# All transposes of an attention and feed-forward layer moved from the matrix engine to transposing transfers

## The diff under test

All turns leave TensorE. The sync engine's queue issues transposing transfers from SBUF to SBUF: one of 128 x 2048 for each block of normed rows (16 + 8), and for each of the 32 chunks and groups one of 128 x 512 each for K, Q and attention's output. They stand in one queue with the loads of x and of the tables. The copies from PSUM by ScalarE and VectorE go; VectorE now reads attention's output from PSUM, takes its moments there and multiplies its rows by the norm weight, which is loaded as 128 x 512 for each group. The later loads of x and the stores of its sum move to ScalarE's queue. Buffers that the turns read come free when a transfer has landed.

```diff
--- before.py
+++ after.py
-    pT = bank("pT", 1024, BF16, 4)
     pS = bank("pS", 512, F32, 5)
     pO = bank("pO", 512, F32, 6)
-    pOT = bank("pOT", 512, BF16, 7)
-    pX = [bank(f"pX{i}", 1024, BF16, 6 + i) for i in range(2)]
...
+                e.wait_ge(s("o_copied"), 8 * g)
             e.dma_start(out=dms[:, :], in_=dm_h.ap()[g]).then_inc(s("masks_landed"), 16)
             e.dma_start(out=qds[:, :], in_=qd_h.ap()[g]).then_inc(s("masks_landed"), 16)
+            e.dma_start(out=rmss[:, :], in_=rmsr_h.ap()[g]).then_inc(s("masks_landed"), 16)
+
+        def turn_normed(tag, n, dst, tc, src):
+            e.wait_ge(s(f"{tag}_normed"), n + 1)
+            e.dma_start_transpose(out=dst[:, :].rearrange("p (k t) -> p k t", t=T)[:, :, tc * 128:(tc + 1) * 128],
+                                  in_=src[:, :]).then_inc(s(f"{tag}_placed{n % 2}"), 16)
+
+        def turn_x(n):
+            turn_normed("ln1", n, xlna if n < 8 else xln, n % 8, xn[n % 2])
+
+        def turn_qk(i):
+            g, m = i // 8, i % 8
+            if i:
+                e.wait_ge(s("scored"), i)
+                e.wait_ge(s("q_decayed"), i)
+            e.wait_ge(s("rotated"), turn_own(g, m, 0) + 1)
+            e.wait_ge(s("proj_act"), SCALAR_READ[own(g, m, 0)])
+            e.dma_start_transpose(out=qkT[:, 512:1024].rearrange("p (h t) -> p h t", h=4), in_=ktok[m % 2][:, :]
+                                  ).then_inc(s("qk_placed"), 16)
+            e.wait_ge(s("rotated"), turn_own(g, m, 1) + 1)
+            e.wait_ge(s("proj_act"), SCALAR_READ[own(g, m, 2)])
+            e.dma_start_transpose(out=qkT[:, 0:512].rearrange("p (h t) -> p h t", h=4), in_=qtok[:, :]
+                                  ).then_inc(s("qk_placed"), 16)
+
+        def turn_o(i):
+            e.wait_ge(s("o_copied"), i + 1)
+            at = i * 512
+            e.dma_start_transpose(out=OT[:, at:at + 512].rearrange("p (h t) -> p h t", h=4), in_=otok[:, :]
+                                  ).then_inc(s("o_placed"), 16)
 
         load_x(0)
         load_x(1)
         for dst, src in ((idents, id_h), (cosp, cosp_h), (sinp, sinp_h), (kds, kd_h), (r128s, r128_h),
-                         (cosm, cosm_h), (sinm, sinm_h), (rmsc, rmsc_h), (H128s, H128_h)):
+                         (cosm, cosm_h), (sinm, sinm_h), (H128s, H128_h)):
             e.dma_start(out=dst[:, :], in_=src.ap()).then_inc(s("consts_landed"), 16)
         load_tables(0)
-        for n in range(2, 16):
-            load_x(n)
-        for g in range(1, 4):
-            load_tables(g)
-
-        def load_x_again(t):
-            if t == 0:
-                e.wait_ge(s("proj_mm"), own(3, 7, 0) + 1)
-            elif t < 3:
-                e.wait_ge(s("proj_mm"), own(3, 7, 1) + 1)
-            elif t == 3:
-                e.wait_ge(s("proj_mm"), own(3, 7, 2) + 1)
-            else:
-                e.wait_ge(s(f"xp_stored{t % 4}"), 16 * (t // 4))
-                e.wait_ge(s("ln2_normed"), t - 3)
-            e.dma_start(out=xs[t % 4][:, :], in_=x_h.ap()[t * 128:(t + 1) * 128, :]).then_inc(s(f"x_again{t % 4}"), 16)
-
-        for t in range(4):
-            load_x_again(t)
+        turn_x(0)
+        load_x(2)
+        turn_x(1)
+        load_x(3)
+        for p in range(8):
+            turn_x(p + 2)
+            load_x(p + 4)
+        for g in range(4):
+            for p in range(3):
+                if g and p == 0:
+                    turn_qk(8 * g - 1)
+                    turn_o(8 * g - 2)
+                if g and p == 2:
+                    turn_o(8 * g - 1)
+                    load_tables(g)
+            for m in range(8):
+                if m >= 1:
+                    turn_qk(8 * g + m - 1)
+                if m >= 2:
+                    turn_o(8 * g + m - 2)
+                if g == 0 and m < 6:
+                    turn_x(10 + m)
+                if g == 0 and m < 4:
+                    load_x(12 + m)
+        turn_qk(31)
+        turn_o(30)
+        turn_o(31)
         for t in range(8):
-            e.wait_ge(s("proj_vec"), VECTOR_READ[outward(t, 3)])
-            e.dma_start(out=xp_hbm.ap()[t], in_=xs[t % 4][:, :]).then_inc(s(f"xp_stored{t % 4}"), 16)
-            if 1 <= t <= 4:
-                load_x_again(t + 3)
+            turn_normed("ln2", t, xln, t, xn2[t % 2])
...
-        def turn_normed(tag, n, src):
-            e.wait_ge(s(f"{tag}_normed"), n + 1)
-            for half in range(2):
-                if n:
-                    e.wait_ge(s(f"{tag}_placed"), 2 * n - 1 + half)
-                for k in range(8):
-                    t = e.transpose(pX[half][:, k * 128:(k + 1) * 128], src[:, (8 * half + k) * 128:(8 * half + k + 1) * 128],
-                                    idents[:, :])
-                t.then_inc(s(f"{tag}_turned"), 1)
-
-        def turn_qk(i):
-            g, m = i // 8, i % 8
-            e.wait_ge(s("rotated"), turn_own(g, m, 1) + 1)
-            e.wait_ge(s("proj_act"), SCALAR_READ[own(g, m, 2)])
-            if i:
-                e.wait_ge(s("qk_placed"), i)
-            for h in range(4):
-                e.transpose(pT[:, h * 128:(h + 1) * 128], qtok[:, HEAD[h]], idents[:, :])
-            for h in range(4):
-                t = e.transpose(pT[:, (4 + h) * 128:(5 + h) * 128], ktok[m % 2][:, HEAD[h]], idents[:, :])
-            t.then_inc(s("qk_turned"), 1)
-
         def score(i):
-            e.wait_ge(s("qk_placed"), i + 1)
+            e.wait_ge(s("qk_placed"), 32 * (i + 1))
...
+                e.wait_ge(s("rotated"), turn_own(g, u - 8, 0) + 1)
+                e.wait_ge(s("proj_act"), SCALAR_READ[own(g, u - 8, 0)])
...
-        turn_normed("ln1", 0, xn[0])
+        e.wait_ge(s("consts_landed"), 16 * 8)
         for g in range(4):
             for p in range(8):
                 if g == 0:
-                    e.wait_ge(s("ln1_placed"), 2 * (p + 1))
+                    e.wait_ge(s(f"ln1_placed{p % 2}"), 16 * (p // 2 + 1))
                 if p == 0:
                     e.wait_ge(s("wk_landed"), 64 * (g + 1))
                 project(ahead(g, p, 0), lambda k: xlna[:, of_chunk(k, p)], WK[g])
...
-        e.wait_ge(s("ln2_placed"), 8)
+        e.wait_ge(s("ln2_placed0"), 32)
+        e.wait_ge(s("ln2_placed1"), 32)
         e.wait_ge(s("w1_landed0"), 16)
         gate(0, 0)
         e.wait_ge(s("w3_landed0"), 16)
         e.wait_ge(s("proj_vec"), VECTOR_READ[outward(7, 2)])
         lin(0, 0)
-        turn_normed("ln2", 7, xn2[1])
-        e.wait_ge(s("ln2_placed"), 16)
+        e.wait_ge(s("ln2_placed0"), 64)
+        e.wait_ge(s("ln2_placed1"), 64)
         gate(0, 1).then_inc(s("gate_mm"), 1)
         lin(0, 1).then_inc(s("lin_mm"), 1)
...
-        def place_qk(i):
-            e.wait_ge(s("qk_turned"), i + 1)
-            if i:
-                e.wait_ge(s("scored"), i)
-                e.wait_ge(s("q_decayed"), i)
-            e.activation(out=qkT[:, :], in_=pT[:, :], func=AF.Copy).then_inc(s("qk_placed"), 1)
...
+        def load_x_again(t):
+            if t == 0:
+                e.wait_ge(s("proj_mm"), own(3, 7, 0) + 1)
+            elif t < 3:
+                e.wait_ge(s("proj_mm"), own(3, 7, 1) + 1)
+            elif t == 3:
+                e.wait_ge(s("proj_mm"), own(3, 7, 2) + 1)
+            else:
+                e.wait_ge(s(f"xp_stored{t % 4}"), 16 * (t // 4))
+                e.wait_ge(s("ln2_normed"), t - 3)
+            e.dma_start(out=xs[t % 4][:, :], in_=x_h.ap()[t * 128:(t + 1) * 128, :]).then_inc(s(f"x_again{t % 4}"), 16)
...
-                e.wait_ge(s(f"{tag}_turned"), 2 * n - 2)
+                e.wait_ge(s(f"{tag}_placed{n % 2}"), 16 * (n // 2))
...
-        def place_o(i):
+        def keep_o(i):
             g, m = i // 8, i % 8
-            at = (8 * g + m) * 512
-            e.wait_ge(s("o_turned"), i + 1)
-            e.tensor_mul(OT[:, at:at + 512].rearrange("p (h t) -> p h t", h=4), pOT[:, :].rearrange("p (h t) -> p h t", h=4),
-                         rmsc[:, 4 * g:4 * g + 4].unsqueeze(2).broadcast_to([128, 4, 128])).then_inc(s("o_placed"), 1)
-
-        def measure_o(i):
-            g, m = i // 8, i % 8
-            e.wait_ge(s("o_copied"), i + 1)
-            e.bn_stats(omom[:, 24 * m + 6 * g:24 * m + 6 * g + 6], otok[:, :]).then_inc(s("o_measured"), 1)
+            e.wait_ge(s("o_mm"), i + 1)
+            if i:
+                e.wait_ge(s("o_placed"), 16 * i)
+            e.bn_stats(omom[:, 24 * m + 6 * g:24 * m + 6 * g + 6], pO[:, :])
+            e.tensor_mul(otok[:, :], pO[:, :], rmss[:, :]).then_inc(s("o_copied"), 1)
```

More of the change, by code:

```diff
@@ L233, in build_program @@
     w2_h = nc.dram_tensor("w2_t", [4, 32, 128, 1024], F32, kind="ExternalInput")
-    rmsc_h = nc.dram_tensor("rms_cols", [128, 16], F32, kind="ExternalInput")
+    rmsr_h = nc.dram_tensor("rms_rows", [4, 128, 512], F32, kind="ExternalInput")
     cosm_h = nc.dram_tensor("cosm", [128, 256], F32, kind="ExternalInput")
@@ L286, in build_program @@
     qds = place("qds", 512, F32, 205824)
[L287 to L301, removed]
```

(118 more changed lines are left out.)

## The computation

```python
def layer(x):
    a = layernorm(x)
    q, k, v = rotary(a @ Wq), rotary(a @ Wk), a @ Wv      # per head, 128 wide
    # per chunk of 128 rows, state kv per head:
    #   out = (q * q_decay) @ kv + ((q @ k.T) * dmask) @ v
    #   kv  = r**128 * kv + (k * k_decay).T @ v
    attn = chunked_decay_attention(q, k, v)
    x = x + (rms_norm(attn) * rms_w) @ Wo
    b = layernorm(x)
    hidden = hadamard(silu(b @ W1.T) * (b @ W3.T)) / sqrt(8192)
    return x + hidden @ W2.T
```

## The kernel as it stood

| | |
|---|---|
| time, median of 3 | 2186.68 us (2186.26 to 2348.83) |
| profiled execution: time, span | 2187.87 us, 2186.2 us |
| spans of the 8 cores | 2180.0 to 2186.2 us |
| granted TensorE clock, mean of a core | 0.998 to 0.999 |
| PE busy, share of the span | 2094.7 us, 96% |
| DVE, ACT, POOL busy | 37%, 13%, 12% |
| PE busy from 60 to 220 us (group 0) | 138.75 of 160 us |
| PE busy from 220 to 560 us (groups 1 and 2) | 337.89 of 340 us |
| DMA, mean over the span | 102 GB/s |

### Profiler output for the unedited kernel

How to read it: one execution, slowest core, us unless ns; L and a number is a source line. 1 busy time by engine, 2 the same in 40 slices (tenths; PEclk the granted TensorE clock), 3 DMA queues, 4 the chain that set the end, 5 groups by cost and what they waited for, 6 DMA issues and landing times.

```text
span 2186.2 us, 28517 instructions; the slowest of 8 cores (2180.0 to 2186.2 us)
## 1 busy us (share of the span) xinstructions
PE 2094.7 (96%) x10525; PEld 993.6 (45%) x10736; DVE 819.0 (37%) x1305; ACT 288.6 (13%) x434; POOL 263.4 (12%) x476
## 2 busy tenths in 40 slices
PE   2789999999999999999999999999999989999999
PEld 0444545445455444444444444444444434444444
DVE  2555334334345441121322124422312592344432
ACT  0223112112022111111111111111111000000000
POOL 0222233233332000000000000000000000000000
PEclk9999999999999999999999999999999999999999
DMA  7535204222743445444444444444444573656572
GB/s 174 136 106 108 49 11 68 49 42 37 125 78 97 136 116 107 77 76 70 76 73 74 77 77 70 76 77 70 76 77 70 151 213 100 211 170 213 164 220 79
DMA packets 62485, 222.67 MB, mean 102 GB/s; under 512 B 7568, under 2 KB 8080, under 8 KB 58256
## 3 DMA queue, kind: packets, MB, share of 16 engines
q0 software_dynamic: 27648, 100.68, 28.3%
q1 hardware_dynamic: 25488, 103.39, 15.0%
q10 hardware_dynamic: 9216, 16.78, 3.0%
HBM read 304.70 MB, written 16.78 MB: 147 GB/s over the span
## 4 chain that ended last, share of the span: by engine, by line
PE 93%; DMA 2%; DVE 2%; issue 2%; ACT 1%; SPq 0%; DVEq 0%; ACTq 0%
PE pP L507 29%; PE pl L698 20%; PE pg L689 20%; PE p L705 19%; DMA H128s<-H 1%; PE pX L516 1%; PE pg L677 1%; PE pg L676 1%; PE pA L574 1%; ACT xlna L760 1%; DMA w2land<-w_t 1%; SPq L380 0%; DVE mom L872 0%; PE pg L653 0%; PE pl L659 0%
## 5 line engine op out<-in xcount | busy, mean ns | idle before, releaser
L689 PE MATMUL pg<-xln,wb 128*128 128x512 bf16 x1976 | 443.0, 379 | 2.1
L698 PE MATMUL pl<-xln,wb 128*128 128x512 bf16 x1976 | 443.0, 379 | 2.1
L705 PE MATMUL p<-wb,hid 128*128 128x512 bf16 x1819 | 404.0, 381 | 11.8 <-DVE xln L1072 5.6
L1083 DVE TENSOR_TENSOR htmp<-gsil,pl 128x1024 bf16<-128x1024 bf16 x64 | 78.2, 1222 | 655.7 <-PE pl L698 643.7
L689 PEld LDWEIGHTS pg<-xln,wb 128*128 128x128 bf16 x2016 | 197.3, 98 | 237.9
L698 PEld LDWEIGHTS pl<-xln,wb 128*128 128x128 bf16 x2016 | 197.3, 98 | 237.8
L705 PEld LDWEIGHTS p<-wb,hid 128*128 128x128 bf16 x1856 | 181.6, 98 | 233.0 <-issue 18.0
L849 ACT ACTIVATE gsil<-pg 128x1024 bf16<-128x1024 f32 x64 | 65.6, 1024 | 771.1 <-PE pg L689 771.1
L1071 DVE TENSOR_TENSOR wb<-w2land 128x512 bf16<-128x512 f32 x128 | 88.6, 692 | 180.8 <-PE p L705 160.3
L1053 DVE TENSOR_TENSOR hid<-hid 128x1024 bf16<-128x1024 bf16 x160 | 110.5, 691 | 9.7 <-ACT hid L841 0.2
L1054 DVE TENSOR_TENSOR hid<-hid 128x1024 bf16<-128x1024 bf16 x160 | 109.9, 687 | 0.0
(11 more groups left out here) (108 smaller groups left out, 1816.0 us busy)
## 6 DMA issues: line engine op xcount, KB each, us to landing
wb<-w_t POOLq DMA_DIRECT2D x128, 512.0 KB, 6.2
w2land<-w_t SPq DMA_DIRECT2D x128, 512.0 KB, 4.2
xland<-xa SPq DMA_DIRECT2D x8, 1024.0 KB, 12.5
xland<-x SPq DMA_DIRECT2D x8, 1024.0 KB, 6.0
xs<-x SPq DMA_DIRECT2D x8, 1024.0 KB, 8.8
xp_s<-xs SPq DMA_DIRECT2D x8, 1024.0 KB, 5.9
xlna<-wo_t POOLq DMA_DIRECT2D x8, 512.0 KB, 17.0
xln<-xp_s ACTq DMA_DIRECT2D x16, 256.0 KB, 16.4
```

What stands on the lines that cost most here:

```text
L689: mm = e.matmul(pg[par][:, HALF[half]], wb1[par][:, k * 128:(k + 1) * 128], xln[:, col(k, half)], start=(k == 0), stop=(k == 15))
L698: mm = e.matmul(pl[par][:, HALF[half]], wb3[par][:, k * 128:(k + 1) * 128], xln[:, col(k, half)], start=(k == 0), stop=(k == 15))
L705: return e.matmul(p8[tc][:, :], hid[:, hs:hs + 128], w2_tile(mblk, d, p), start=(at == 0), stop=(at == 63))
L1083: e.tensor_mul(htmp[par][:, :], gsil[par][:, :], pl[par][:, :]).then_inc(s("gated"), 1)
```

## On the chip

The edit cost 2.2% of the run time.

The changed kernel takes 2233.69 us (median of 4, 2230.22 to 2239.2) against 2186.26 us: a ratio of 1.0218, interval [1.0195, 1.024]. It is slower by some 47 us; whether by more than 2% isn't settled, since the interval reaches to both sides of 1.02. The profiled execution took 2232.02 us; its cores span 2203.0 to 2230.5 us, where those of before lay within 2180.0 to 2186.2 us, and their mean granted clock is 0.977 to 0.983, where it was 0.998.

The account below looks back on a forecast made before the run. TensorE was taken to bound the kernel where the change acts. Added waits of 84 us against 33 us removed gave +50 us, so 2235 us was predicted, range 2150 to 2350.

Parts of the forecast that it names:

- What was removed: Turns leaving TensorE: 0.67 us in each of 32 chunks, 12 us for normed rows; some 33 us saved for certain.
- The turn beside loads: All groups: 4 us turns miss their 5.6 us beside weight loads, 2 chunks of 4 us each; +30 us.
- Group 0 ahead: Group 0's chunks ahead: next x load waits behind the turn, 13.8 us a chunk instead of about 10; +30 us.
- The bare turns: Two 128 x 2048 turns, before the first projection and before the feed-forward's second half, stand bare; +14 us.
- Group 0's own chunks: Four own chunks of group 0 overfill the queue; +10 us.

## Afterwards

### Why the prediction was right, and where its sum was not

**The main cause.** The changed kernel is slower because transposing transfers meet weight loads. A turn of 128 KB goes through the DMA engines as 512 packets of 256 bytes; while a weight load is under way, these get through about one for one with its packets of 4096 bytes, some 40 in a microsecond, and a turn that lands in 2.4 us on its own takes 18 to 21 us, K's and then Q's behind it. TensorE, which was hardly ever idle in groups 1 to 3, stands still for about 14 us in the own chunks of groups 1 and 2 and 10 in those of group 3 (15.5 in group 1 on the slowest core) and comes back at half its clock for another 5 us. On the mean of the cores the own chunks of the four groups grew by 45 us, and all the rest shrank by 11. With the weight loads of two groups moved to where no turn is on the path, the stalls of these two groups were gone and the time fell from 2233.7 to 2201.6 us; with the loads cut to next to nothing it fell to 2172.4; with plain copies of the same bytes in place of the turns of K, Q and output, the wait in group 1 fell from 15.5 to 4.6 us. The Trainium skill, in "DMA: Bandwidth & Descriptors", section "Queues, rings and completion order", says that each DMA engine takes turns between the queues that have work, a packet at a time; the counts of this trace fit that (38 to 38, 39 to 41 in a microsecond), though they don't show the order on a single engine.

**What was removed.** The prediction took 33 us as certain: 0.67 us for the turns of a chunk and 0.9 us for one of normed rows. It can be seen where no turn meets a load. With the loads of groups 2 and 3 moved, or all cut, the own chunks of a group fell from 93.8 to 89.4 us and its chunks ahead by 0.9, 5.3 us for 8 chunks (0.66 each). With the normed rows alone turned by transfers the outward projection fell from 118.3 to 112.1 us, 0.89 for each of seven turns. This step was right.

**The turn beside loads.** The prediction said that a turn of 4 us fits the 5.6 us that it has, but not beside weight loads, and allowed 2 chunks of 4 us in each group, 30 us in all. The mechanism was right and the size was not: it was one stall of 13 to 15.5 us in each of groups 1 and 2, and of 17 to 20 in group 0. On the mean of the cores the own chunks of the four groups took 17.8, 16.9, 16.2 and 13.8 us longer than with the loads cut: 64.7 us, twice the term. The packet counts say why: a turn is lengthened not by a share of its bytes but by a wait for each of its packets.

**Group 0 ahead.** The prediction added 30 us, since the load of the next x would stand behind a turn of 8 us in the same queue. This step was wrong, and in its sign: the stage fell from 83.4 to 77.1 us. The turn there took 7.1 us at the median and the load of x landed in 7.3 us, not the 12.5 us of before that the sum had used, and TensorE no longer waits for ScalarE's copies between chunks (16.3 us in eight waits before). The one long wait, 15.9 us on the slowest core, was again for a turn beside a weight load.

**The bare turns.** 14 us were added for a turn ahead of the first projection and one ahead of the feed-forward part's second half. Neither shows: the first projection began at 44.2 us against 44.4 (the first turn, beside the first weight loads, was done 24 us after its issue, but TensorE had waited as long for a table of constants before), and the gate and linear part took 914.7 against 914.0.

**Group 0's own chunks.** 10 us were added because four own chunks would overfill the queue. This step was about right, though the changed kernel hides it behind the meeting with the loads. With the weight loads cut TensorE waited in just the four chunks in which a load of x stands ahead of the turns of K and Q, 1.2 to 3.0 us each and 8.0 in all on the slowest core. The stage still took 100.5 us, 6.4 less than before, since the turns themselves and the waits for VectorE's and ScalarE's copies out of PSUM (5.7 us idle before) had left it. That it grew from 106.9 to 118.3 us in the changed kernel is due to the loads.

**The sum.** +84 against -33 gave +50, and +47 was measured. What was removed and the queue in group 0's own chunks came out about as forecast. That the total fits as well is luck: 44 us were added for things that cost nothing (the load of x behind the turns in group 0's chunks ahead, and the bare turns), while the meeting with weight loads cost 65 and not 30. A last part was not foreseen: the time is that of the slowest core. The mean of the cores rose by 34.4 us and the slowest by 44.3, mainly because the outward projection, where the last K and Q are turned while x is loaded again, took 111.4 us on one core and 130.5 on another (128.4 on the slowest). With the normed rows alone turned by transfers it took 112.1 us on all eight.

**What stays open.** Why the transfers of some cores slow down so much after attention, with three queues at work, and of others not, isn't settled. That the stall of the outward projection needs a turn of K and Q on the path is shown: with these turned by TensorE it took 112.1 us on every core, with plain copies in their place 111.2 to 115.9. But it isn't the sharing one for one of the main cause: on the slowest core of the kernel with its weight loads cut, from 673 to 680 us, all three queues together started only 1 to 13 packets of data in a microsecond, where weight load and turn together start some 80. What sets its length on a core was not tried.

### What to carry to other kernels

A transposing transfer that is quick alone can be many times as long beside a bulk load, since it has many small packets and each, by the counts here, waits for a large one of the other queue; cost it by its packets against the rate of packets under load, and look at the largest time to landing and not at the median. Taking 0.67 us a chunk from a full TensorE is a sure gain only if the new path has slack in the worst place: here 5.6 us against 20. A turn also stands behind whatever went out before it in its own queue: 8.0 us in four chunks here, behind loads of x. If such turns are wanted, put the bulk loads where no turn is on the path; moved so for two groups, the loads gave back 32 of the 47 us.

### What the runs showed of the hardware

- Alone, a 128 KB turn lands 2.4 us after its issue and a plain copy of the same bytes in its place 2.0; beside the same weight load, behind another turn or copy, it was 20.8 us and 9.9. The Trainium skill, in "Advanced Engine Details and Errata", section "X-Bar Transpose (TRN2)", says that transposing transfers are as fast as regular ones: nearly so here alone, and not beside a load.
- The issue of a 128 KB turn keeps the sync engine's queue for 1.19 us, that of a plain copy for 0.47; behind a stretched turn the next issue itself was held, for 9.49 us in group 1.
- A pause of 15.5 us of TensorE was followed by 5 us at a granted clock of 0.50, which made a projection 5.96 us long in place of 3.62, about 2.3 us on top of the pause.
- With turns, stores of x and weight loads of three queues at once, a 512 KB turn took 38.6 us on one core of the kernel that turns only the normed rows by transfers, and in the same stretch two weight loads of 512 KB took 32.8 and 37.3 us, which otherwise land in some 5 us.
